# A decoder kernel's cross attention computed in 64x64 tiles of TensorE, with its order of work changed

## What was changed

All matmuls of the scores, of the mix and of the output become 64x64 tiles: 64 rows (half `g`, one head of a pair) by 64 columns (half `b`, one sequence), four of them one behind the other in four different quarters of the array. `ctxT`, `ctxd` hold no zero blocks any more and are not filled; `wvo` is kept twice, with the head halves in either order. The output goes to two sums in banks 6 and 7 that DVE adds to `X` one after the other. It is made one tick later than the mix (`OUT` 4, `MIX` 3). The turns of the layer norms go to banks 0 and 1, which are the query's. Layer-norm moments move to the tick before, the first to the stage `fold`. The casts `wza_high` go from DVE to ACT. `scored` and `mixed` count once a tile. Cut to its core:

```diff
-        nx = Norm(stream_norms, T, norm_sets[0], bank[6][:, 0:P], lambda n: norm_sets[0][0][n % 2][:], lambda n: hT[n % 2][:])
-        nz = Norm(store_norms, 0, norm_sets[1], bank[6][:, P:2 * P], lambda n: norm_sets[1][0][n % 2][:], lambda n: HT[:, n, :], rounds=True)
+        nx = Norm(stream_norms, T, norm_sets[0], bank[0][:, 0:P], lambda n: norm_sets[0][0][n % 2][:], lambda n: hT[n % 2][:])
+        nz = Norm(store_norms, 0, norm_sets[1], bank[1][:, 0:P], lambda n: norm_sets[1][0][n % 2][:], lambda n: HT[:, n, :], rounds=True)
...
+        ov = twice("ov", [P, 2, JX, S], at=w2)
...
-            filled.on(POOL.memset(wvT[:], 0.0))
...
+            for k in range(2):
+                for j in range(4 * k, 4 * k + 4):
+                    m = PE.matmul(bank[k][:, j % 4 * P:(j % 4 + 1) * P], wqT[:, j, :], wkT[:, j, :], start=True, stop=True)
+                m.then_inc(folded, 1)
+            for k in range(2):
+                for j in range(4 * k, 4 * k + 4):
+                    for g in range(2):
+                        half = slice(g * DX, (g + 1) * DX)
+                        m = PE.matmul(bank[2 + 2 * g + k][:, j % 4 * P:(j % 4 + 1) * P], wvT[half, j, :], wox[half, j, :], start=True, stop=True)
+                m.then_inc(folded, 1)
...
+        out_sums = [bank[7][:, 0:D], bank[6][:, 0:D]]
+        QUERY, SCORE, MIX, OUT, ZTURN = 1, 2, 3, 4, 5
+        def half_of(b, g):
+            k = (b + g) % 2
+            return slice(k * S, (k + 1) * S)
         def cross_query(n):
-            PE.wait_ge(nx.moved, nx.base + n + 1)
-            if n > 0:
-                PE.wait_ge(q_moved, 2 * n)
             for k in range(2):
+                if k == 0:
+                    PE.wait_ge(nx.moved, nx.base + n + 1)
+                elif n >= ZTURN - QUERY:
+                    PE.wait_ge(nz_lowered, n + QUERY - ZTURN + 1)
+                    PE.wait_ge(nz_pooled, n + QUERY - ZTURN + 1)
+                if n > 0:
+                    PE.wait_ge(q_moved, 2 * n - 1 + k)
                 for j in range(4):
                     m = PE.matmul(bank[k][:, j * P:(j + 1) * P], wqk[:, 4 * k + j, :], hT[n % 2][:], start=True, stop=True)
                 m.then_inc(queried, 1)
...
             PE.wait_ge(keys_in[u], (n // 2 + 1) * 32)
             if n > 0:
                 PE.wait_ge(shifted, 4 * n)
+            for j in range(JX):
+                for b in range(2):
+                    for g in range(2):
+                        rows_b, half = slice(b * S, (b + 1) * S), slice(g * CD, (g + 1) * CD)
+                        m = PE.matmul(bank[2 + g][rows_b, j * S:(j + 1) * S], qx[u][half, j, rows_b], ctxT[u][half, b, :],
+                                      start=True, stop=True)
+            m.then_inc(scored, 1)
+        def cross_turn(n):
+            PE.wait_ge(shared, 2 * n + 2)
+            if n > 0:
+                PE.wait_ge(mix_moved, 2 * n)
             for k in range(2):
-                for j in range(4):
-                    for b in range(2):
-                        m = PE.matmul(bank[2 + k][b * S:(b + 1) * S, j * P:(j + 1) * P],
-                                      qx[u][:, 4 * k + j, b * S:(b + 1) * S], ctxT[u][:, b, :], start=True, stop=True)
-                m.then_inc(scored, 1)
-        def cross_turn(n):
-            for k in range(2):
-                PE.wait_ge(shared, 2 * n + k + 1)
-                if n > 0:
-                    PE.wait_ge(mix_moved, 2 * n)
                 for j in range(4 * k, 4 * k + 4):
                     m = PE.transpose(bank[4 + k][:, (j % 4) * P:(j % 4 + 1) * P],
                                      pr[n % 2][:, 2 * j:2 * j + 2, :].rearrange("p h m -> p (h m)"), ident)
...
             PE.wait_ge(p_moved, 2 * n + 2)
             PE.wait_ge(vals_in[u], (n // 2 + 1) * 32)
             for b in range(2):
-                PE.matmul(bank[4 + b][:], ctxd[u][:, b, :], prT[u][:, :, b * S:(b + 1) * S], start=True, stop=True).then_inc(mixed, 1)
+                for g in range(2):
+                    half, there = slice(g * S, (g + 1) * S), half_of(b, g)
+                    m = PE.matmul(bank[4 + g][there, :], ctxd[u][half, b, :], prT[u][half, :, b * S:(b + 1) * S], start=True, stop=True)
+            m.then_inc(mixed, 1)
         def cross_out(n):
             PE.wait_ge(mix_moved, 2 * n + 2)
             if n > 0:
-                PE.wait_ge(streamedx, n)
+                PE.wait_ge(streamedx, 2 * n)
             for j in range(JX):
-                m = PE.matmul(bank[7][:, 0:D], ov[n % 2][:, j, :], wvo[:, j, :], start=(j == 0), stop=(j == JX - 1))
+                for b in range(2):
+                    for g in range(2):
+                        half = half_of(b, g)
+                        m = PE.matmul(out_sums[(b + g) % 2][b * S:(b + 1) * S, :], ov[n % 2][half, g, j, :], wvo[half, g, j, :],
+                                      start=(j == 0), stop=(j == JX - 1))
             m.then_inc(projectedx, 1)
         def cross_norm_turn(n):
-            if n >= ZONE_LAG:
-                PE.wait_ge(nz_lowered, n - ZONE_LAG + 1)
-                PE.wait_ge(nz_pooled, n - ZONE_LAG + 1)
+            if n > 0:
+                PE.wait_ge(q_moved, 2 * n - 1)
             norm_turn(nx, n)
         def zone_norm_turn(n):
-            PE.wait_ge(nx.moved, nx.base + min(n + ZONE_LAG, T))
+            PE.wait_ge(q_moved, 2 * min(n + ZTURN - QUERY, T))
             if n > 0:
                 PE.wait_ge(nz_lowered, n)
                 PE.wait_ge(nz_pooled, n)
...
         def tensor_cross():
             ends(PE, 2)
-            for m in range(T + ZONE_LAG):
-                run(cross_turn, m - 3)
-                run(cross_norm_turn, m - 1)
-                run(zone_norm_turn, m - ZONE_LAG)
-                run(cross_score, m - 2)
-                run(cross_mix, m - 3)
-                run(cross_query, m - 1)
-                run(cross_out, m - 3)
+            for m in range(T + ZTURN):
+                run(cross_score, m - SCORE)
+                run(cross_out, m - OUT)
+                run(cross_norm_turn, m - QUERY)
+                run(zone_norm_turn, m - ZTURN)
+                run(cross_turn, m - MIX)
+                run(cross_query, m - QUERY)
+                run(cross_mix, m - MIX)
             PE.drain().then_inc(pe_end, 1)
...
         def cross_shift(n):
             u = n % 2
+            DVE.wait_ge(scored, n + 1)
+            if n > 1:
+                DVE.wait_ge(p_turned, 2 * n - 2)
             for k in range(2):
-                heads = slice(8 * k, 8 * k + 8)
+                heads = slice(k, HX, 2)
                 s = bank[2 + k][:].rearrange("p (h m) -> p h m", h=8)
-                DVE.wait_ge(scored, 2 * n + k + 1)
-                if n > 1:
-                    DVE.wait_ge(p_turned, 2 * n - 2)
                 DVE.tensor_reduce(top[u][:, heads], s, AX.X, ALU.max).then_inc(shifted, 1)
                 DVE.wait_ge(shifted, 4 * n + 2 * k + 1)
                 DVE.tensor_tensor(pr[u][:, heads, :], s, top[u][:, heads].unsqueeze(2).to_broadcast([P, 8, S]),
...
...
         def cross_stream(n):
             DVE.wait_ge(projectedx, n + 1)
             DVE.wait_ge(nx_added, n + 1)
-            DVE.tensor_tensor(X[:, n, :], X[:, n, :], bank[7][:, 0:D], ALU.add).then_inc(streamedx, 1)
+            DVE.tensor_tensor(X[:, n, :], X[:, n, :], out_sums[0], ALU.add).then_inc(streamedx, 1)
+            DVE.wait_ge(streamedx, 2 * n + 1)
+            DVE.tensor_tensor(X[:, n, :], X[:, n, :], out_sums[1], ALU.add).then_inc(streamedx, 1)
...
+        def zone_moments(n):
+            DVE.wait_ge(streamedx, 2 * n + 2)
             norm_moments(nz, n)
+            norm_gather(nz, n)
+            norm_invert(nz, n)
         def zone_lower(n):
             DVE.wait_ge(nz.moved, nz.base + n + 1)
             DVE.tensor_tensor(HT_low[:, n, :].bitcast(F32R), nz.turn, HT[:, n, :], ALU.subtract).then_inc(nz_lowered, 1)
             DVE.tensor_reduce(pooled[:, 2 * n:2 * n + 2], nz.turn.rearrange("p (b n) -> p b n", b=2), AX.X, ALU.add).then_inc(nz_pooled, 1)
-        def zone_round(n):
-            part = slice(n * ZONE_PART, (n + 1) * ZONE_PART)
-            DVE.tensor_copy(wza_high[:, part].bitcast(F32R), narrow_mem[:, part]).then_inc(wza_rounded, 1)
         def vector_cross():
             ends(DVE, 2)
-            DVE.wait_ge(zones_ld.sem, zones_ld.n)
-            for m in range(T + ZONE_LAG):
-                run(cross_norm_apply, m - 1)
-                run(zone_norm_apply, m - ZONE_LAG)
-                run(lambda n: norm_moments(nx, n), m)
-                run(zone_norm_moments, m - 4)
-                run(lambda n: norm_gather(nx, n), m)
-                run(lambda n: norm_gather(nz, n), m - 4)
-                run(lambda n: norm_invert(nx, n), m)
-                run(lambda n: norm_invert(nz, n), m - 4)
-                run(cross_shift, m - 2)
-                run(cross_share, m - 2)
-                run(zone_lower, m - ZONE_LAG)
-                run(zone_round, m)
```

(114 more changed lines are left out.)

6 lines of the change are left out of this document (3 added, 3 removed).

## The computation

```python
x = x + linear_attention(layernorm(x))        # L0_attn
q = layernorm(x)                              # L0_xattn, kv = ctx_512
qh = (q @ Wq).reshape(B, N, 16, 64).transpose(0, 2, 1, 3)
kh = (kv @ Wk).reshape(B, M, 16, 64).transpose(0, 2, 1, 3)
vh = (kv @ Wv).reshape(B, M, 16, 64).transpose(0, 2, 1, 3)
scores = jnp.einsum('bhnd,bhmd->bhnm', qh, kh) * 64 ** -0.5
attn = jax.nn.softmax(scores, axis=-1)
out = jnp.einsum('bhnm,bhmd->bhnd', attn, vh)
x = x + out.transpose(0, 2, 1, 3).reshape(B, N, 1024) @ Wo + bo
x = x + zones(layernorm(x))                   # L0_ffn, 8 zones; then layer 1
```

## Baseline

| | before |
|---|---|
| measured, median of 3 runs | 778.54 us (776.36 to 781.28) |
| the profiled execution: its own time, its span | 776.52 us, 775.1 us |
| PE busy over the span | 662.6 us (85%) |
| PE weight loads busy | 520.0 us (67%) |
| DVE busy | 434.2 us (56%) |
| ACT busy | 335.0 us (43%) |
| POOL busy | 289.1 us (37%) |
| mean granted clock of PE | 0.932 |
| chain that ended last | PE 67%, issue 13%, DVE 9%, POOL 5%, ACT 3% |

### One profiled run, no edit

How to read it: one execution, slowest core, us unless ns; L and a number is a source line. 1 busy time by engine, 2 the same in 40 slices (tenths; PEclk the granted TensorE clock), 3 DMA queues, 4 the chain that set the end, 5 groups by cost and what they waited for, 6 DMA issues and landing times.

```text
span 775.1 us, 17489 instructions
## 1 busy us (share of the span) xinstructions
PE 662.6 (85%) x5135; PEld 520.0 (67%) x5135; DVE 434.2 (56%) x1686; ACT 335.0 (43%) x797; POOL 289.1 (37%) x517
## 2 busy tenths in 40 slices
PE   2986999999965999996677999999887699999990
PEld 1655877777744999995455787878774466666660
DVE  2984666666643444444245546565555656666665
ACT  2542444444432666664333444434332244444440
POOL 3423545555432222221323122233350755555551
PEclk9998999999995999999557999999998799999995
DMA  6750000000009999960980000000011223333325
GB/s 193 203 181 14 15 15 16 14 15 15 15 1 160 146 172 161 149 97 27 321 305 2 1 2 3 2 10 20 17 39 35 68 77 83 83 83 85 82 76 170
DMA packets 83387, 61.52 MB, mean 79 GB/s; under 512 B 19952, under 2 KB 72560, under 8 KB 83168
## 3 DMA queue, kind: packets, MB, share of 16 engines
q1 hardware_dynamic: 78960, 53.88, 33.9%
q0 software_dynamic: 2528, 5.20, 1.9%
q10 hardware_dynamic: 1808, 1.31, 0.5%
HBM read 37.16 MB, written 23.22 MB: 78 GB/s over the span
## 4 chain that ended last, share of the span: by engine, by line
PE 67%; issue 13%; DVE 9%; POOL 5%; ACT 3%; DMA 1%; SPq 1%; DVEq 0%; POOLq 0%; ACTq 0%
PE banks L871 6%; PE banks L1224 6%; PE banks L1685 5%; PE banks L1686 5%; PE banks L1703 5%; PE banks L634 4%; PE banks L608 4%; PE banks L627 4%; PE banks L596 4%; PE banks L863 3%; PE banks L1695 3%; PE banks L854 2%; PE banks L1214 2%; PE banks L856 2%; PE banks L855 2%
## 5 line engine op out<-in xcount | busy, mean ns | idle before, releaser
L311 POOL TENSOR_TENSOR rstd<-ve,neghalf 128x1 f32<-128x1 f32 x80 | 44.5, 562 | 120.5 <-DVE ve L305 119.9
L1831 POOL DMA_INDIRECT answers<-yn,answer_at x47 | 49.2, 1047 | 64.5 <-DVE yn L1795 63.0
L1703 PEld LDWEIGHTS banks<-narrow_mem,ghid 128*128 128x128 f32 x376 | 49.9, 195 | 29.3 <-issue 29.3
L1339 DVE SCALAR_TENSOR_TENSOR X<-banks,gate,X 128x128 f32<-128x128 f32 x128 | 36.0, 344 | 58.8 <-PE banks L1224 58.8
L1224 PE MATMUL banks<-wpo,ghid 128*128 128x128 f32 x512 | 63.9, 278 | 2.6 <-DVE X L1339 2.6
L1224 PEld LDWEIGHTS banks<-wpo,ghid 128*128 128x128 f32 x512 | 60.5, 192 | 5.7 <-issue 2.4
L1023 DVE TENSOR_TENSOR YT<-YT,banks 128x64 f32 x104 | 23.0, 221 | 70.4 <-PE banks L879 62.7
L1769 DVE TENSOR_TENSOR ghid<-ghid,banks 128x512 f32<-128x512 f32 x47 | 32.3, 686 | 53.3 <-PE banks L1686 53.3
L1551 ACT ACTIVATE ghid<-banks 128x512 f32<-128x512 f32 x64 | 38.2, 598 | 55.0 <-PE banks L1216 51.6
L1057 POOL CAST zx<-HT 128x128 fp32r x104 | 28.7, 300 | 86.5 <-PE banks L856 77.7
L794 POOL TENSOR_TENSOR pr<-pr,tot 128x512 f32<-128x512 f32 x32 | 34.3, 1092 | 70.7 <-DVE tot L686 70.7
(11 more groups left out here) (277 smaller groups left out, 1695.1 us busy)
## 6 DMA issues: line engine op xcount, KB each, us to landing
routed_rows<-pad_row SPq DMA_DIRECT2D x1, 16576.5 KB, 111.8
w<-in_L_ffn_W SPq DMA_DIRECT2D x2, 4096.0 KB, 27.3
gb<-in_gamma_beta SPq DMA_DIRECT2D x47, 128.0 KB, 3.0
xg<-routed_rows SPq DMA_DIRECT2D x47, 64.5 KB, 2.3
narrow_mem<-in_L_ffn_Wa SPq DMA_DIRECT2D x1, 2048.0 KB, 11.5
wpi<-in_proj_inT SPq DMA_DIRECT2D x1, 1024.0 KB, 17.7
ctxT<-in_ctxT SPq DMA_DIRECT2D x32, 32.0 KB, 2.2
ctxd<-in_ctx SPq DMA_DIRECT2D x32, 32.0 KB, 2.2
```

What stands on the lines that cost most here:

```text
L311: POOL.tensor_tensor(z.rstd[n % 2][:], z.ve[n % 2][:], neghalf[:, 0:1], ALU.pow).then_inc(z.root, 1)
L1339: DVE.scalar_tensor_tensor(out=X[:, t, :], in0=narrows[:, j * P:(j + 1) * P], scalar=gate[:, t, e:e + 1], in1=X[:, t, :], op0=ALU.mult, op ...
L1703: m = PE.matmul(bank[5][:, 0:D], prodT[n % 2][:, c, :], narrow_mem[:, bass.ds(e + c * D, D)], start=(c == 0), stop=(c == C1 - 1))
L1831: POOL.indirect_dma_start(a["answers"], bass.IndirectOffsetOnAxis(ap=answer_at[n % ANSWERS][:, 0:1], axis=0), yn[n % ANSWERS][:], None).th ...
```

## Expected

PE was taken to set the pace: the 9.66 us tick loses 1.6 us by tiles and 0.2 by order, giving 7.9, taken as 8.0 for DVE. Sixteen ticks save 26 us, the start 1 to 2: 751 us, range 738 to 770.

## On the chip

Change in run time: -3.4%.

| | before | after |
|---|---|---|
| measured, median | 779.78 us (4 runs, 776.36 to 781.28) | 752.43 us (4 runs, 751.76 to 754.47) |
| ratio after / before | | 0.9662, 95% interval 0.9639 to 0.9685 |
| the profiled execution: its own time, its span | 776.52 us, 775.1 us | 752.62 us, 751.3 us |
| first to last query of the cross stage | 67.03 to 209.23 us: 142.2 us | 66.91 to 182.67 us: 115.8 us |
| most frequent tick | 9.66 us | 7.98 us |

A forecast was written before the change was run, and what follows sets the result against it.

The forecast's parts named there:

- Small tiles run side by side: Cross stage on PE: four 64x64 tiles run side by side; scores 1.1 us, mix 1.0, output 1.9, so 1.6 us less a tick.
- The strongest counter-case: Scores and output: small tiles with full weight reloads cost 59 ns each, tick grows 3.0 us, kernel 827 us; slower had 0.08.
- The output a tick later and the turns between longer work are worth 0.2 us: Cross stage: the mix's copy leaves PE's way and layer norms' turns lie between longer work, worth 0.2 us a tick.
- DVE stays at 6.5 us of work: Cross stage: DVE keeps 6.5 us of work a tick, with one cast less and one add more.
- DVE comes close, so 8.0: Cross stage: DVE's steps wait for each other, so it comes close and the tick is taken as 8.0 us, not 7.9.
- 1 to 2 us more at the stage's start: Start of the cross stage: fills left out and moments made early save 1 to 2 us more.

## Afterwards

### Why the prediction came out right, and where its steps did not

The prediction said 751 us with a range of 738 to 770. The change took the kernel from 779.78 to 752.43 us (ratio 0.9662, 0.9639 to 0.9685). A tick is one round of the cross stage, from one query to the next. It was forecast at 8.0 us; the most frequent one is 7.98 us, and the average fell from 9.48 to 7.72 us. Two terms behind the forecast were mis-sized and had opposite signs, so that the number came out this close is in part luck.

**The main cause.** The cross stage is shorter by 26.4 us from first to last query (142.2 to 115.8), because TensorE's waits around its turns went and its work of a tick fell from about 8.5 to 7.0 us, and the gain needs both parts. The new order alone (with the norm turns in the query's banks, the moments made early and the cast on ScalarE), with the wide matmuls of before, took 765.97 us and cut the tick from 9.66 to 8.47 us, nearly all of it around TensorE's turns (from the first turn to the next long group 2.20 us before, 1.09 in the new order). The tiles with the order of before (and the turns in the query's banks) took 774.83 us, with a tick of 9.31 us, against 770.09 us and 8.95 us with the norm turns' banks and an earlier `zone_lower` (the step of DVE that reads the second norm turn out of its bank) alone. Together order and tiles give 752.43 us. The tiles cut TensorE's work in a tick by 1.5 to 1.6 us, and the order is what lets a part of that be used: with wide matmuls in the new order TensorE is busy for 100% of the time, with tiles in the old order for 83%. In the new order the turn of a tile's shares comes more than a tick after its scores; in the old one it stood 7.56 us behind them and 1.75 ahead of the next scores, which makes the 9.31 us.

**Small tiles run side by side: right, in all three sizes.** Estimated were 1.1 us for the scores, 1.0 for the mix and 1.9 for the output; measured are 1.11 to 1.16, 0.98 and 1.90 us. The 64 records of the scores take 17 to 18 ns each. The strongest counter-case, 59 ns for a record as in the wide scores and 827 us for the kernel, did not occur. The Trainium skill, "TensorEngine Tiling (Array Packing)", section "Tiling Modes", states that different tiles can load weights and multiply in parallel; the trace agrees, with 64 loads and 64 matmuls within 1.16 us.

**"The output a tick later and the turns between longer work are worth 0.2 us": this step failed.** The order was worth 1.19 us of a tick (with wide matmuls). Of that, 0.71 came with the turns' banks and an earlier `zone_lower` alone (tick 8.95 us, kernel 770.09 us): before, the second layer-norm turn stood 0.64 us in every tick until ScalarE had copied the first, since the two turns shared bank 6 and the kernel had it wait for that copy. That wait stood in the timeline of before, between the turn of the shares and the scores, and was left out of the sum.

**"DVE stays at 6.5 us of work": this step failed too.** DVE is busy for 7.6 us of a tick of 7.98 us. The two layer-norm applies grew from 0.59 to 1.44 us, because they now come right after the sums of the shares, while GpSimd multiplies these shares; the longest single apply took 1085 ns instead of 340, and they end about when the multiply ends. It is the order that does this and not the tiles: with the new order and wide matmuls the longest apply took 1080 ns, with the tiles in the old order 343. With the multiply cut to one share in 64 the applies took 346 ns in the median, the tick 7.23 us and the kernel 746.19 us. With the multiply whole and the applies put ahead of the sums they took 346 ns as well, but DVE then waited for the root and the multiply began later; the average tick was 7.55 us and the kernel took 751.01 us, not told from 752.43. So DVE, full at 96%, keeps TensorE's work of about 7.0 us (its groups where none of them waits) from making a tick of 7.2 us, and that hangs on the multiply; how much is the hold-up alone is open. Of the 1.6 us that the tiles saved 0.5 arrived in the most frequent tick (8.47 to 7.98 us) and 0.74 in the average one (8.46 to 7.72). The Trainium skill, "SBUF — State Buffer", section "Who interferes with whom", says that `tensor_scalar` on VectorE can take the port pair that it shares with GpSimd, and that whichever issues second is blocked until the first has finished, while `tensor_reduce` never is on trn2. By that rule the trace agrees: up to 1085 ns for an apply beside a multiply of 1048, and 0.65 to 0.69 us for the sums of the shares before and after.

**"DVE comes close, so 8.0": right in the number, and not argued from a row.** The allowance of 0.1 us over TensorE's 7.9 stood for waits between DVE's steps; what is there is a hold-up of 0.85 us and TensorE's spare time of 1.0 us a tick.

**The narrow scores alone** showed only in the first five ticks. With the scores put back to the wide form and all else changed, these took 8.02 us on average instead of 7.22. The first tick differs by 1.65 us, with a wait of 1.57 us for a load in it, the other four by 0.25 to 0.83 each. In the second of them DVE was busy for 5.2 us of 7.6, and by the fifth for 7.25 of 7.60, as the work for the next stage's layer norm comes in; the ten ticks behind took 7.95 and 7.97 us, and TensorE was full with wide scores. The kernel with them took 760.48 us, 8 us more; 4.4 us of that is in the traces' spans (3.8 between first and last query), the rest is open.

**"1 to 2 us more at the stage's start": about right, and hidden.** From the last output of the linear stage to the first query the profiled executions took 10.13 us before (56.90 to 67.03) and 8.91 after (58.00 to 66.91), so 1.2 us went. TensorE's wait ahead of the first norm turn, whose moments are now made early, fell from 4.46 to 1.64 us; what the fills left out gave was not measured by itself. It does not show in the time of the first query, as the linear stage, which is unchanged, ended 1.1 us later after; before, it ended earlier in that execution than in any other kernel here (57.70 to 58.92). The saving would have been larger in this execution: the 16 records of the key weights took 3.65 us at a granted clock of 0.54, near the lower level (1.2 GHz), after a linear stage at 1.00 in which TensorE was busy for 6.0 of the last 8 us (50 to 58 us); in the kernel with the order alone they took 2.02 us at 1.00 (2.4 GHz), and the whole stretch 7.43 us. Before, the low clock came at the first query instead (0.50 from 67 to 71 us). Why it fell at one place or the other is open.

From first to last query the stage lost 26.4 us; 1.0 went back at the stage's end and 1.7 behind it, so the span lost 23.8 us. The medians differ by 27.4 us, as the profiled execution of before (776.52 us) was among its fastest. About 1.7 of the 26.4 us is the low clock of the first query before (its 16 records took 3.78 us, and 2.05 after), which no run ties to the change.

### What to carry to other kernels

Price a tick by three sums, not one: the engine that is full, the next engine with its work as it will be in the new order, and the longest loop from one step of a tile to the step that must come before the next tile's. A cut on the full engine is worth only what the larger of the other two leaves. Look at which operations of VectorE will run while GpSimd works: here, with a layer-norm apply put beside a multiply of 2 us, 0.75 of the 1.24 us that the tiles could have brought to the most frequent tick (8.47 to 7.23 us, with the multiply cut short) did not arrive. Moving the apply away is not enough by itself, as the kernel with the norms applied first shows (751.01 us). And read a saving from the average tick: the first ticks, in which some engines have less to do, can have another limit than the rest.

### What the runs showed of the hardware that was not expected

- A hold-up of VectorE by GpSimd can be nearly a whole operation long: a layer-norm apply takes 340 ns alone and up to 1085 ns beside a multiply of 1.05 us. The sums of the shares (0.65 us) are not held beside it, nor, where the norms are applied first, the maxima (0.69 us).
- In two ticks of the profiled stage after (0.62 and 0.47 us), the output's 64 records were broken by a pause for which no releaser is shown. One, from the timeline of TensorE after:

```profile
155.34 1.10 PE L666 MATMUL banks<-wvo,ov 64*64 64x128 f32 x31 [0.16 <-ACT ov L789]
156.91 1.14 PE L666 MATMUL banks<-wvo,ov 64*64 64x128 f32 x33 [0.47 <-issue]
```

The kernel has 20,181 instructions instead of 17,489 in the trace. The kernel with the short multiply has as many instructions and no such pause in this stage, the one with the norms applied first has one of 0.20 us, so the number of small matmuls alone does not bring them; what does is open.
